# A decoder layer on one core: attention probabilities transposed through device memory and VectorE instead of on TensorE

**Profile.** The page is one execution under the profiler, slowest core; times in us unless marked ns, Lnnn a source line. Parts: engine busy times, 40 slices in busy tenths (PEclk is TensorE's granted clock), DMA queues, the critical chain, the costliest instruction groups (busy, mean ns, idle before and its releaser), DMA issues.

```text
span 479.8 us, 11059 instructions
## 1 busy us (share of the span) xinstructions
PE 466.3 (97%) x4276; PEld 388.5 (81%) x4276; DVE 393.6 (82%) x692; ACT 270.4 (56%) x469; POOL 275.4 (57%) x307
## 2 busy tenths in 40 slices
PE   8999999999999999999999999999999999979995
PEld 8878887878888888888888888888888888757774
DVE  2678788888889888988888888898988789777656
ACT  4473647846384638364835483648355736675435
POOL 3386645845395539554945593559356643756504
PEclk9999999999999999999999999999999999999998
DMA  8966200350115011601141026101210000000004
GB/s 283 299 209 122 80 1 1 89 154 1 46 44 153 0 44 44 154 0 44 44 122 43 33 49 148 44 0 44 87 44 0 25 0 3 1 1 2 0 2 175
DMA packets 47653, 31.60 MB, mean 66 GB/s; under 512 B 21385, under 2 KB 40073, under 8 KB 47626
## 3 DMA queue, kind: packets, MB, share of 16 engines
q1 hardware_dynamic: 47626, 31.25, 22.6%
HBM read 29.15 MB, written 2.10 MB: 65 GB/s over the span
## 4 chain that ended last, share of the span: by engine, by line
PE 85%; SPq 4%; DVE 3%; ACT 3%; issue 2%; DMA 1%; POOL 1%; ACTq 0%; POOLq 0%
PE bank L329 26%; PE bank L330 25%; PE bank L331 25%; PE bank L437 7%; SPq L253 2%; PE bank L446 2%; DMA WQr<-in_L_xattn_wq_dram 1%; PE bank L335 1%; ACT VWh L859 1%; DVE BST L1284 1%; ACT WQr L859 0%; SPq L257 0%; DVE XTl L1236 0%; DVE X L1435 0%; PE bank L471 0%
## 5 line engine op out<-in xcount | busy, mean ns | idle before, releaser
L1857 POOL TENSOR_TENSOR QS<-QS,SIN 128x512 f32<-128x512 f32 x64 | 83.0, 1297 | 115.9 <-ACT QS L859 115.4
L329 PE MATMUL bank<-XTh,WQh 128*128 128x512 f32 x256 | 101.0, 395 | 0.0
L330 PE MATMUL bank<-XTl,WQh 128*128 128x512 f32 x256 | 99.8, 390 | 0.0
L331 PE MATMUL bank<-XTh,WQl 128*128 128x512 f32 x256 | 99.8, 390 | 0.0
L1236 DVE TENSOR_TENSOR VWl<-bank,VWh 64x512 fp32r<-64x512 f32 x120 | 82.5, 688 | 14.8 <-ACT VWh L859 13.2
L859 ACT ACTIVATE VWh<-bank 64x512 fp32r<-64x512 f32 x128 | 75.8, 592 | 21.1 <-PE bank L331 18.8
L859 ACT ACTIVATE QS<-bank 128x512 f32<-128x512 f32 x64 | 38.3, 598 | 69.5 <-PE bank L331 69.3
L1368 DVE TENSOR_TENSOR bank<-bank,COS 128x512 f32<-128x512 f32 x64 | 44.6, 697 | 15.0 <-ACT QS L859 14.0
L329 PEld LDWEIGHTS bank<-XTh,WQh 128*128 128x128 f32 x256 | 48.1, 188 | 10.5 <-DVE QR L1380 0.2
L331 PEld LDWEIGHTS bank<-XTh,WQl 128*128 128x128 f32 x256 | 48.0, 188 | 10.2
L330 PEld LDWEIGHTS bank<-XTl,WQh 128*128 128x128 f32 x256 | 48.1, 188 | 9.6
(11 more groups left out here) (171 smaller groups left out, 954.2 us busy)
## 6 DMA issues: line engine op xcount, KB each, us to landing
WQr<-in_L_xattn_wq_dram SPq DMA_DIRECT2D x16, 512.0 KB, 3.7
WOr<-in_L_xattn_wo_dram SPq DMA_DIRECT2D x8, 1024.0 KB, 5.9
KVr<-in_L_xattn_wk_dram SPq DMA_DIRECT2D x8, 256.0 KB, 6.1
KVr<-in_L_xattn_wv_dram SPq DMA_DIRECT2D x8, 256.0 KB, 6.2
out_dram<-X SPq DMA_DIRECT2D x8, 256.0 KB, 2.0
X<-in_x_dram SPq DMA_DIRECT2D x3, 512.0 KB, 10.2
FT<-in_L_attn_w_dram SPq DMA_DIRECT2D x4, 256.0 KB, 4.6
WOr<-in_L_attn_w_dram SPq DMA_DIRECT2D x4, 256.0 KB, 5.6
```

Source lines behind the costliest of these rows:

```text
L329: pe.matmul(o, lh, rh, start=start, stop=False)
L330: pe.matmul(o, lh, rl, start=False, stop=False)
L331: return pe.matmul(o, ll, rh, start=False, stop=stop)
L1857: pool.tensor_tensor(q, q, SIN[:, :].unsqueeze(1).broadcast_to([P, 2, S]), ALU.mult)\
```

**Old kernel.**

| what | value |
|---|---|
| median of 3 runs | 480.65 us (480.08 to 480.66) |
| the profiled execution's own time | 481.57 us |
| its span in the trace | 479.8 us |
| TensorE matmul (PE) | 466.3 us, 97% |
| VectorE (DVE) | 393.6 us, 82% |
| ScalarE (ACT) | 270.4 us, 56% |
| GpSimd (POOL) | 275.4 us, 57% |
| share of TensorE in the chain that ended last | 85% |
| DMA packets | 47653, 31.60 MB |

**Computes.**

```python
q = (query @ wq).reshape(bs, sq, HQ, DK).transpose(0, 2, 1, 3)
k = (key @ wk).reshape(bs, sk, HKV, DK)
v = (value @ wv).reshape(bs, sk, HKV, DV)
k = jnp.repeat(k, n_groups, axis=2).transpose(0, 2, 1, 3)
v = jnp.repeat(v, n_groups, axis=2).transpose(0, 2, 1, 3)
q = apply_rope(q, pos)
k = apply_rope(k, curr_seq_pos + jnp.arange(sk))
scores = jnp.einsum('bhqd,bhkd->bhqk', q, k) / scale
attn = jax.nn.softmax(scores + m[:, None, :, :], axis=-1)
out = jnp.einsum('bhqk,bhkd->bhqd', attn, v)
out = out.transpose(0, 2, 1, 3).reshape(bs, sq, HQ * DV)
return out @ wo
```

**Patch.** In groups 0 to 6, and for unit 0 of the last group, the normalized probabilities (SM) are stored to a scratch tensor in device memory by a DMA, read back by four DMAs that put each 32 x 32 block in the transposed block's place (pieces of 128 bytes, one buffer PB for all units), and turned within the blocks by VectorE's transpose, back into SM. ScalarE then copies the high part from SM, and GpSimd subtracts for the low part, where VectorE did so from PSUM before. TensorE's small transposes are gone; units 1 to 3 of the last group keep whole transposes. The DMA queue's order puts the stores and loads of units 2 and 3 ahead of the load of the output weights; the pieces of the third stage's weights come later in it. Every engine's order in the loop, and the PSUM banks, are laid out anew. In the last group the second four products of values and output weights are taken out of PSUM by batch (half_hi, half_raw, half_lo, half_split), those of one batch first; a square root of ScalarE with no reader (root_table) stands ahead of the tail's.

```diff
--- before.py
+++ after.py
+        PB = sb("PB", [P, HALF])
+        SAVE = nc.dram_tensor("probs_save", (2, P, HALF), F32, kind="Internal").ap()
...
+        def sm_unit(g, u):
+
+            if isinstance(g, int) and g == LAST and u > 1:
+                return KVr[:, u % 2, :, :].rearrange("p c n -> p (c n)")
+            return SM[:, u % 2, :]
...
         def n_scored(g, u):
 
-            alone = isinstance(g, int) and (g == LAST or g == 0 and u < 2)
+            alone = isinstance(g, int) and (g == LAST and u > 1 or g == 0 and u < 2)
             return n_unit(g, u if alone else u // 2 * 2 + 1)
 
...
         def a_bank(g, t):
 
             if isinstance(g, int) and g == LAST:
-                return (7, 6, 7, 6, 0, 1, 2, 3)[t]
+                return (6, 7, 6, 7, 4, 5, 0, 1)[t]
             return A_BANKS[t]
 
         def t_bank(g, u):
-            return (7, 7, 4, 5)[u] if isinstance(g, int) and g == LAST else T_BANK_ALONE
-
-        def n_last_vw(n):
-
-            return n_vw(LAST, n) if n < 2 else n_vw(LAST, n - 2)
-
-        def n_raw(n):
-            return (2, 3, 6, 7).index(n) + 1
+            return (0, 4, 5)[u - 1]
+
+        def half_rows(j, h):
+            return slice(64 * (h % 2), 64 * (h % 2) + 64), h // 2, 2 + j
+
+        def n_half(j, h):
+
+            return G * j + ((2, 3, 0, 1) if j else (0, 1, 2, 3)).index(h) + 1
+
...
+            def spread(g, u):
+
+                n = UNITS * g + u
+                sp.wait_ge(sm["p_done"], n + 1)
+                load(SAVE[u % 2], SM[:, u % 2, :], "p_saved")
+                if n > 0:
+                    sp.wait_ge(sm["pt_turned"], n)
+                sp.wait_ge(sm["p_saved"], 16 * (n + 1))
+                for i in range(4):
+                    src = SAVE[u % 2].rearrange("(j r) (t i s) -> i r t j s", r=32, i=4, s=32)
+                    load(PB[32 * i:32 * i + 32, :].rearrange("r (t j s) -> r t j s", t=4, s=32), src[i], "pt_in")
+
             load_wq(0, 0)
             sp.wait_ge(sm["w1_lo_first"], 1)
             sp.wait_ge(sm["w1_lo_rest"], C - 1)
...
             for g in range(HKV - 1):
                 sp.wait_ge(sm["wq_lo"], G * (g + 1))
                 load_wq(g + 1, 0)
-                if 0 < g < PIECES:
-                    sp.wait_ge(sm["ft_turned"], g)
-                    load_piece(g)
+                if g > 0:
+                    spread(g - 1, 2)
+                    spread(g - 1, 3)
                 sp.wait_ge(sm["wo_lo"], G * (g + 1))
                 load_wo(g + 1)
                 if g + 2 < HKV:
                     sp.wait_ge(sm["wkv_lo"], 2 * (g + 2))
                     load_kv(g + 2)
+                if 0 < g < PIECES:
+                    sp.wait_ge(sm["ft_turned"], g)
+                    load_piece(g)
                 sp.wait_ge(sm["wq_lo"], G * (g + 1) + 2)
                 load_wq(g + 1, 1)
+                spread(g, 0)
+                spread(g, 1)
+            for u in (2, 3):
+                spread(LAST - 1, u)
+            spread(LAST, 0)
...
-            def pair_transposes():
-
-                for n in range(8):
-                    for a in range(2):
-                        r = slice(64 * a, 64 * a + 64)
-                        m = pe.transpose(t_quads()[:, a, n, :], SM[r, n // 4, n % 4 * P:(n % 4 + 1) * P], ID[r, r])
-                return m
-
             def score_pair(g, u):
 
-                pe.wait_ge(sm["p_done"], UNITS * g + u - 1)
                 pe.wait_ge(sm["q_rot"], 2 * UNITS * g + 2 * u + 2)
                 if u == 1:
                     pe.wait_ge(sm["k_rot"], g + 1)
                 pe.sem_inc(sm["s_begun"], 1)
-                pair_transposes().then_inc(sm["t_mm"], 2)
                 unit_scores(u - 1)
                 unit_scores(u).then_inc(sm["s_mm"], 2)
...
             def attend(g, t):
                 half = t // 4
-                if t % 4 == 0:
+                if isinstance(g, int) and g == LAST and t == 4:
+                    pe.wait_ge(sm["pt_lo_last"], 3)
+                elif isinstance(g, int) and g == LAST and t == 0:
+                    pe.wait_ge(sm["pt_lo"], UNITS * LAST + 1)
+                    pe.wait_ge(sm["pt_lo_last"], 1)
+                elif t % 4 == 0:
                     pe.wait_ge(sm["pt_lo"], UNITS * g + 2 * half + 2)
                 if isinstance(g, int) and g == LAST:
                     if t == 0:
-                        pe.wait_ge(sm["vw_lo"], n_last_vw(1))
+                        pe.wait_ge(sm["vw_lo"], n_vw(LAST, 1))
                         pe.wait_ge(sm["vw_split"], 1)
-                    elif t == 4:
-                        pe.wait_ge(sm["vw_lo"], n_last_vw(5))
-                        pe.wait_ge(sm["vw_split"], 2)
+                    elif t == 4 or t == 6:
+                        pe.wait_ge(sm["half_lo"], t - 2)
+                        pe.wait_ge(sm["half_split"], t // 2 - 1)
                 elif t % 4 == 0:
                     pe.wait_ge(sm["vw_lo"], n_vw(g, t + 3))
                 for pair in range(2):
...
             with pe.Fori(1, LAST) as g:
                 pe.wait_ge(sm["k_cos"], g + 1)
                 query(g, 0, 0)
-                pe.wait_ge(sm["x_added"], n_added(g - 2, 7))
+                pe.wait_ge(sm["x_added"], n_added(g - 2, 6))
                 value_out(g - 1, 5, 6)
-                pe.wait_ge(sm["x_added"], n_added(g - 2, 6))
-                value_out(g - 1, 6, 7)
+                pe.wait_ge(sm["s_sub"], n_unit(g - 1, 1))
+                score_pair(g - 1, 3)
                 pe.wait_ge(sm["q_rot"], n_rot(g - 1, 3, 0))
                 values(g)
+                pe.wait_ge(sm["x_added"], n_added(g - 2, 7))
+                value_out(g - 1, 6, 7)
                 pe.wait_ge(sm["vw_lo"], n_vw(g - 1, 4))
                 value_out(g - 1, 7, 3)
                 pe.wait_ge(sm["q_rot"], n_rot(g - 1, 3, 1))
                 query(g, 0, 1)
-                pe.wait_ge(sm["s_sub"], n_unit(g - 1, 1))
-                pe.wait_ge(sm["vw_lo"], n_vw(g - 1, 6))
-                score_pair(g - 1, 3)
                 pe.wait_ge(sm["v_lo"], g + 1)
                 query(g, 1, 0)
-                pe.wait_ge(sm["vw_lo"], n_vw(g - 1, 7))
-                value_out(g, 0, 3)
-                pe.wait_ge(sm["pt_lo"], n_unit(g - 1, 1))
+                pe.wait_ge(sm["vw_lo"], n_vw(g - 1, 5))
                 attend(g - 1, 0)
-                pe.wait_ge(sm["pt_lo"], n_unit(g - 1, 1))
+                pe.wait_ge(sm["vw_lo"], n_vw(g - 1, 6))
                 attend(g - 1, 1)
                 pe.wait_ge(sm["q_rot"], n_rot(g, 0, 1))
                 query(g, 1, 1)
                 pe.wait_ge(sm["x_added"], n_added(g - 1, 1))
                 attend(g - 1, 2)
+                pe.wait_ge(sm["vw_lo"], n_vw(g - 1, 7))
+                attend(g - 1, 3)
                 pe.wait_ge(sm["x_added"], n_added(g - 1, 0))
-                attend(g - 1, 3)
+                value_out(g, 0, 6)
                 pe.wait_ge(sm["q_rot"], n_rot(g, 0, 0))
                 query(g, 2, 0)
+                pe.wait_ge(sm["s_sub"], n_unit(g - 1, 3))
+                score_pair(g, 1)
                 pe.wait_ge(sm["x_added"], n_added(g - 1, 2))
-                value_out(g, 1, 6)
-                pe.wait_ge(sm["vw_lo"], n_vw(g, 0))
-                value_out(g, 2, 3)
+                value_out(g, 1, 7)
                 pe.wait_ge(sm["q_rot"], n_rot(g, 1, 1))
                 query(g, 2, 1)
-                pe.wait_ge(sm["s_sub"], n_unit(g - 1, 3))
-                pe.wait_ge(sm["vw_lo"], n_vw(g, 1))
                 pe.wait_ge(sm["x_added"], n_added(g - 1, 3))
-                score_pair(g, 1)
-                pe.wait_ge(sm["vw_lo"], n_vw(g, 2))
-                value_out(g, 3, 3)
+                value_out(g, 2, 3)
                 pe.wait_ge(sm["q_rot"], n_rot(g, 1, 0))
                 query(g, 3, 0)
-                pe.wait_ge(sm["pt_lo"], n_unit(g - 1, 3))
-                attend(g - 1, 4)
+                pe.wait_ge(sm["vw_lo"], n_vw(g, 0))
+                value_out(g, 3, 6)
                 pe.wait_ge(sm["q_rot"], n_rot(g, 2, 0))
                 keys(g + 1)
-                pe.wait_ge(sm["vw_lo"], n_vw(g, 3))
+                pe.wait_ge(sm["vw_lo"], n_vw(g, 1))
+                attend(g - 1, 4)
+                pe.wait_ge(sm["vw_lo"], n_vw(g, 2))
                 attend(g - 1, 5)
-                pe.wait_ge(sm["pt_lo"], n_unit(g - 1, 3))
-                attend(g - 1, 6)
                 pe.wait_ge(sm["q_rot"], n_rot(g, 2, 1))
                 query(g, 3, 1)
+                pe.wait_ge(sm["vw_lo"], n_vw(g, 3))
+                attend(g - 1, 6)
                 pe.wait_ge(sm["x_added"], n_added(g - 1, 4))
                 attend(g - 1, 7)
                 pe.wait_ge(sm["x_added"], n_added(g - 1, 5))
...
-                act.activation(SM[:, u % 2, :], SM[:, u % 2, :], ACT.Exp).then_inc(sm["s_exp"], 1)
+                act.activation(sm_unit(g, u), sm_unit(g, u), ACT.Exp).then_inc(sm["s_exp"], 1)
 
             def pt_hi(g, u):
```

(285 more changed lines are left out.)

238 lines of the change are left out of this document (90 added, 148 removed).

**After the run.** The edit cost 3.2% of the run time.

The changed kernel took 495.54 us (median; 495.16 to 496.96), against 480.55 us for the kernel before in the same series: a ratio of 1.0317, 95% interval 1.0299 to 1.0334. It is 15.0 us slower.

A forecast was written before the change was run, and what follows sets the result against it. The prediction took TensorE to bound the loop, busy for all 50.00 us between 210 and 260 us. From 480.65 us it took 10.6 us of gains and added 2.6 us back: 472.6 us, between 466 and 484 us.

The forecast's parts named there:

- 10.6 us as gained: Sum of gains: 8.3 us of small transposes, 1.3 us of full transposes in the last group, 1 us from values by batch.
- 2.6 for all that is added: Given back for loads sharing one buffer and for VectorE possibly standing before the turn; other added work lies beside TensorE.
- the single buffer that the prediction named: Loads of 128-byte pieces have one buffer, so the second unit's loads start only after the first unit is turned.
- VectorE's free time, under 7 us in 50: In the loop VectorE works 43.31 of 50.00 us between 210 and 260 us; it may stand before the turn.
- 8.3 us for 13 calls of sixteen small transposes: Thirteen TensorE calls transposing pairs of probability units, 0.64 us each on the chain that sets the end, go: 8.3 us.
- 1.3 us from fewer whole transposes: In the last group full transposes fall from six calls to three, at 0.44 us each: 1.3 us gained.
- 1 us from values taken out by batch: Estimated 1 us recovered of the 2.4 us that TensorE idles between 420 and 430 us.
- The way to slower that it named: Turns hold VectorE 9.2 us per group against 6.7 free; seven groups lose 17.5 us, giving 487.6 us; chance of slower 0.21.

**Why the prediction was wrong.**

The changed kernel took 495.5 us where 472.6 was predicted, and lay outside the range of 466 to 484 us. It was slower than the kernel before by 15.0 us, where 8 us faster was forecast.

**Main cause.** The transposed probabilities return from device memory too late for engines that take their work in a fixed order. With the store and the loads taken out and the blocks turned in place, the kernel took 482.1 us: the wait for the trip costs 13.5 of the 15.0 us by which it is slower. With the same traffic kept but nobody waiting for it, it took 482.3 us, so it is the wait and not the traffic. With one plain load for the four scattered ones it took 483.6 us, and VectorE's wait before its turns shrank from 17.0 us in 15 places to 1.5 us in one. With GpSimd's added subtractions cut to an eighth it still took 494.8 us.

**Two steps failed, each by some 11 to 12 us.** The prediction took 10.6 us as gained and gave back 2.6 for all that is added. The trip cost 13.5 us and not 2.6: 10.9 too little. And without the trip the kernel took 482.1 us where 480.65 - 10.6 = 470.05 should have been left: 12.0 us more. 11.0 of them lie in the loop, where the new order makes TensorE wait, and that was no term of the sum. Together the two are the 22.9 us between forecast and measurement.

**The first: the price of the trip.** The prediction said that the added work lies beside TensorE, listed its parts (a store of 2.0 us, loads of 2.3 us, a turn of 0.71 us), and gave back 2.6 us in all. The single durations were right to half a microsecond in the median (2.5, 2.5 and 0.71); their sum as a chain was never made. From the end of the probabilities to the landing of the last load it was 6.5 to 11.7 us over the 29 units, 9.3 in the median. One of them, in the last of the loop's six passes (a pass is the loop's work for one group), took 8.9 us to the turn: 4.28 for a store issued right behind a 512 KB weight load, three times 0.64 us until the last load is issued, 2.55 for its landing. The issuing, 2.6 us of the queue for each unit, was no term of the sum at all, though the trace of the kernel before has it: four 64 KB loads in a row kept the queue for 1.9 us. And the queue works off its two units one behind the other, with the store's landing between them (57.3 us of waiting in the span); the single buffer that the prediction named held it for only 5.5 us. VectorE's order, when nobody waited for the loads, came to the turns of units 2, 3, 0 and 1 6.3, 8.4, 8.5 and 10.6 us after the probabilities; the trips of units 2 and 3 were longer than that in every pass. With one plain load the trips were 4.6 to 8.7 us long, 5.9 in the median.

**How the delay reaches TensorE.** The prediction took VectorE's free time, under 7 us in 50, as a cushion. Free time helps only if it lies where the wait does. The first turn of a pass is VectorE's first instruction in it, and ScalarE's copy of it is ScalarE's first, ahead of the copies of query and value products from PSUM. ScalarE waited 48.1 us for turns in the span; without the trip it still waited 28.6 us for them between 60 and 480 us, so only part of that wait is the trip's. So a late turn holds the next steps of both engines, and their results reach TensorE late: in the chain between 325 and 345 us DMA, the queue, VectorE and ScalarE stand and TensorE does not. By stages, the traced run with the trip is longer than the one without it by 5.0 us in the first pass, 2.8 in passes 2 to 4 together, 4.1 in passes 5 and 6 and 1.8 behind the loop.

**The first pass.** It took 53.2 us instead of 48.0. The queue stood behind a weight load whose buffer came free late, the store landed 4.47 us after its issue, and TensorE stood still for 4.6 us. Its granted clock then was 0.50 between 100 and 104 us, and its products started 0.43 us apart instead of 0.23, so that ten of them took 4.3 us in place of 2.3; it was back at full clock in the window from 108 to 112 us. Without the trip this pass took 48.2 us.

**Passes 5 and 6.** They took 1.1 us more than passes 2 to 4; there the queue spends 8 us on sixteen small loads of third-stage weights, or 7.3 on eight, right before the weight load and the store, where the change had put them. With the plain load all passes from the second on took 47.4 us, so this too came in only through the length of the trip.

**The second: a gain that nothing holds back.** The prediction took 8.3 us for 13 calls of sixteen small transposes, 0.64 us each, as long as nothing new makes TensorE wait, and had no term for the new order. The size was right: from the start of the last product ahead of a call to the start of the first behind it the kernel before took 0.97 us, and the same place without a call 0.32. With fourteen of the sixteen transposes of each call taken out of the kernel before, it took 475.7 us, 4.8 us less. That is less than 14/16 of 8.3, since the first two transposes of a call take 0.20 us by themselves, and in the old order the gain did show.

In the new order it does not. Without the trip a pass takes 47.4 us; in the kernel before it took 46.8, and 46.0 with fewer transposes. TensorE waits 1.6 us in each pass for a rotation of VectorE, in the changed kernel as well as without the trip, and that takes back the 1.3 us of two calls and more. Moved ahead in VectorE's order (still without the trip), the rotation was in time, but a wait of 1.4 us for VectorE's sum took its place, and the pass took 47.2 us (480.4 us in all). So it is not the position of one instruction that holds the new order; the two waits, both for VectorE, point to its order as a whole and to its hand-overs with ScalarE, but no run here settles that. Another position of the turns was not tried.

**The terms of the last group.** The prediction had 1.3 us from fewer whole transposes and 1 us from values taken out by batch. They can only be read together: without the trip the last group and the tail take 110.3 us against 112.6, with 0.64 us of small transposes among the 2.3 gained, so that 1.7 us are left for the two terms of 2.3. In the changed kernel 1.8 us of the gain are lost again.

**The way to slower that it named.** The prediction did name turns that hold VectorE by a landing, at 487.6 us, and took it as the less likely case. The place was right, but not the account. Its 17.5 us for the delay are above the 13.5 measured, and VectorE waited in 15 of 29 places. It came out 8 us too low because it still counted the whole 10.6 us as gained.

The Trainium skill, page "DMA: Bandwidth & Descriptors", section "Anatomy of one DMA — SWDGE (gpsimd) path", puts a fixed cost of about 2.0 us on a DMA and says that completion rather than setup dominates it. It describes GpSimd's path, and the queue here is SyncE's. The landings agree with the size: 2.5 us for 64 KB in scattered pieces, 2.7 us for 256 KB in a plain load. The queue's time to issue is not small here for a scattered load, 0.64 us against 0.34 for the plain one.

The same skill, page "VectorE: DVE Perf Modes", section "The three transpose paths", says that a VectorE transpose yields separate 32 x 32 blocks and not one 128 x 128 transpose. That is why the blocks have to be moved in this kernel: the turn itself takes 0.71 us, and the moving 6.5 to 11.7.

**What to carry to other kernels.**

Work moved off the bounding engine is cheap only if its whole chain, from the last producer to the first consumer, fits the gap that the consumer's order leaves. Add the chain up: wait in the queue, store landing, issue of every load, last landing, and set it against that gap, not against the share of time that an engine is idle. Where data must go out and come back, fewer DMAs shorten the trip: one plain load in place of four took it from 9.3 to 5.9 us in the median. It is worth trying, though no run here did, to put the instruction that waits for them further back in the order of an engine that also feeds the bounding one. Before such a move, take the work out of the kernel as it is, to see what it is worth in the old order; then run the new order without the added trip, to see what the order itself costs. Here the first gave 4.8 us for most of the transposes. The second came out 1.4 us slower than the kernel before, so the order had taken the whole gain away before the trip had cost anything.

**What the runs showed of the hardware.**

- A scattered load of 64 KB in pieces of 128 bytes kept the queue for 0.64 us, a plain one of 256 KB for 0.34 us; they landed after 2.5 and 2.7 us.
- A 256 KB store landed in 2.0 us when it was issued 3.0 us behind a 512 KB load, in 4.3 us when it was issued 1.1 us behind one, and in 4.5 us when it was issued 0.4 us behind one.
- Stores and loads of 15 MB more in the span, 65 thousand more packets (113077 against 47652), with nobody waiting for them, made a difference of 0.2 us to the run without them.
- A call of sixteen small transposes stood on the chain with 0.64 us, one of two with 0.22 us (0.9% of 48 us for two calls). By the starts of TensorE's instructions it was 0.20 us for the first two and 0.44 for the other fourteen together.
- After TensorE had stood still for 4.6 us, its granted clock was at half for about 4 us, and its products started 0.43 us apart instead of 0.23.
